# Input order, norm order and the place of Tanh at the start of a four-layer transformer kernel

**Trace summary.** One profiled execution on the slowest core, in us unless ns is written; L12 is line 12 of the kernel. 1 busy time (PEld: TensorE's weight loads), 2 busy tenths in 40 slices (PEclk: granted clock), 3 DMA queues, 4 the chain that ended last, 5 costly groups with the idle time before them and its releaser, 6 DMA issues.

```text
span 796.3 us, 11372 instructions
## 1 busy us (share of the span) xinstructions
PE 690.1 (87%) x3536; PEld 435.6 (55%) x3536; DVE 481.5 (60%) x1330; ACT 354.7 (45%) x934; POOL 341.5 (43%) x600
## 2 busy tenths in 40 slices
PE   1989999999999999999988999986877678732798
PEld 1445555555555555555556777764544446631577
DVE  2456576675756757657586566662466656546933
ACT  1366555566555664656454455543534332000122
POOL 4646465474655746537355465634233232100000
PEclk9999999999999999999999999998999987555799
DMA  8810000000000000000000000030000000000003
GB/s 275 280 44 1 1 0 1 1 1 2 1 1 0 1 2 1 1 2 0 1 1 1 2 1 2 1 106 1 1 1 0 1 1 0 1 0 0 0 1 106
DMA packets 17802, 16.79 MB, mean 21 GB/s; under 512 B 4049, under 2 KB 16849, under 8 KB 17745
## 3 DMA queue, kind: packets, MB, share of 16 engines
q1 hardware_dynamic: 16736, 15.55, 6.1%
q10 hardware_dynamic: 1008, 0.53, 0.2%
HBM read 13.99 MB, written 2.10 MB: 20 GB/s over the span
## 4 chain that ended last, share of the span: by engine, by line
PE 79%; DVE 10%; issue 4%; ACT 2%; POOL 2%; DMA 1%; POOLq 0%; SPq 0%; DVEq 0%; ACTq 0%
PE bank L1795 17%; PE bank L1856 8%; PE bank L1882 7%; PE bank L1864 7%; PE bank L1087 5%; PE bank L1891 4%; PE bank L961 3%; PE bank L1843 3%; PE bank L1150 2%; PE bank L987 2%; PE bank L1237 2%; PE bank L1012 2%; PE bank L1272 2%; PE bank L1246 2%; PE bank L972 2%
## 5 line engine op out<-in xcount | busy, mean ns | idle before, releaser
L1795 PE MATMUL bank<-arena 128*128 128x512 f32 x256 | 124.6, 611 | 3.8 <-ACT arena L1649 2.6
L1379 POOL TENSOR_TENSOR rnorm<-sumsq,half 128x8 f32<-128x8 f32 x48 | 80.0, 1668 | 4.0
L1795 PEld LDWEIGHTS bank<-arena 128*128 128x128 f32 x256 | 44.4, 192 | 54.7 <-issue 48.2
L1384 POOL TENSOR_SCALAR probs<-probs,recip_a 128x512 f32<-128x512 f32 x64 | 44.7, 706 | 68.3 <-DVE recip_a L1522 66.9
L1856 PE MATMUL bank<-arena 64*128 64x512 f32 x256 | 72.3, 641 | 1.9 <-ACT arena L1665 1.0
L1384 POOL TENSOR_SCALAR scores<-scores,recip_a 128x512 f32<-128x512 f32 x64 | 43.9, 693 | 62.8 <-DVE recip_a L1522 60.7
L1683 ACT ACTIVATE scores<-scores,negmax 128x512 f32<-128x512 f32 x64 | 45.7, 714 | 55.4 <-DVE negmax L1515 55.4
L1683 ACT ACTIVATE probs<-probs,negmax 128x512 f32<-128x512 f32 x64 | 45.8, 721 | 54.4 <-DVE negmax L1515 54.4
L1882 PE MATMUL bank<-probsT,arena 128*64 128x256 f32 x512 | 62.3, 385 | 1.8 <-ACT hT_all L1673 1.1
L1515 DVE CUSTOM_DVE_ANT_0 scores<-bank,mask_row 128x512 f32<-128x512 f32 x64 | 41.5, 685 | 31.3 <-PE bank L1856 18.9
L1504 DVE TENSOR_TENSOR arena<-bank,rnorm 128x512 f32<-128x512 f32 x48 | 33.1, 690 | 38.1 <-POOL rnorm L1379 36.3
(11 more groups left out here) (215 smaller groups left out, 1464.2 us busy)
## 6 DMA issues: line engine op xcount, KB each, us to landing
head_tab<-in_head_weights SPq DMA_DIRECT2D x1, 3072.0 KB
c_all<-in_ctx SPq DMA_DIRECT2D x4, 512.0 KB, 10.4
x_all<-in_x SPq DMA_DIRECT2D x4, 512.0 KB, 10.9
head_tab<-in_L_ffn_experts SPq DMA_DIRECT2D x1, 2048.0 KB, 8.4
out<-x_all SPq DMA_DIRECT2D x8, 256.0 KB, 2.1
arena<-in_L_xattn_Wkv SPq DMA_DIRECT2D x2, 512.0 KB, 10.1
h_all<-in_L_xattn_Wq SPq DMA_DIRECT2D x1, 512.0 KB, 11.0
h_all<-in_L_xattn_Wo SPq DMA_DIRECT2D x1, 512.0 KB, 14.4
```

What stands on the lines that cost most here:

```text
L1379: pool_.tensor_tensor(rnorm[:, i, :], sumsq[:, i, :], half[:, 0:HA], ALU.pow).then_inc(a_rn, 1)
L1384: pool_.tensor_scalar(tile, tile, recip_a[:, at:at + 1], 1.0, ALU.mult, ALU.mult).then_inc(a_sc, 1)
L1795: last = pe_.matmul(banks[bank][:, :], xT_a[:, k, P * t:P * t + P], w[:, k, :], start=k == 0, stop=k == ND - 1)
```

**Starting point.**

- time, median of 3 runs: 802.92 us (798.65 to 803.46)
- the profiled execution: its time: 798.25 us
- the profiled execution: its span: 796.3 us
- PE busy (share of span): 690.1 us (87%)
- DVE busy: 481.5 us (60%)
- ACT busy: 354.7 us (45%)
- POOL busy: 341.5 us (43%)
- chain that ended last, PE: 79%
- chain that ended last, DVE: 10%
- chain that ended last, DMA: 1%

**Computes.**

```python
# x, ctx_1024: (8, 256, 256) float32
def _L0_xattn_ref(x, latents, mask, ...):
    x = layer_norm(x, ln_x_w, ln_x_b)
    latents = layer_norm(latents, ln_l_w, ln_l_b)
    q = latents @ Wq
    kv_input = jnp.concatenate([x, latents], axis=1)
    k, v = jnp.split(kv_input @ Wkv, 2, axis=-1)
    ...                                   # to 8 heads of 64
    q = l2norm(q) * q_scale
    k = l2norm(k) * k_scale
    sim = jnp.einsum('bhid,bhjd->bhij', q, k) * 8.0
    sim = jnp.where(full_mask, sim, max_neg)
    out = softmax(sim) @ v
    return layer_norm(out @ Wo, ln_o_w, ln_o_b)

x = x + jnp.tanh(g_xattn[0]) * _L0_xattn_ref(ctx_1024, _layernorm(x), mask_BxS2_bk0, ...)
x = x + jnp.tanh(g_ffn[0])   * _L0_ffn_ref(_layernorm(x), ...)
x = x + jnp.tanh(g_xattn[1]) * _L1_xattn_ref(_layernorm(x), ctx_1024, ctx_1024, ...)
x = x + jnp.tanh(g_ffn[1])   * _L1_ffn_ref(_layernorm(x), ...)
```

**Change tried.** The inputs come in five parts: batch 0, batch 1, and then three pairs. The first layer's weights follow batch 0, and the output weights follow batch 1, where they followed batches 0 and 1 and batches 2 and 3. DVE takes the norm of batch 0 ahead of the statistics of batch 1. ACT waits for the gates alone and takes their Tanh as its first activation; the other four small loads (head scales, two output norm rows, mask) are issued by ACT only after that.

```diff
-SMALL = 6
+SMALL = 4
+PARTS = ((0, 1), (1, 2), (2, 4), (4, 6), (6, 8))
...
-            for i in range(4):
-                sp.dma_start(c_all[:, 4 * i:4 * i + 4, :], c_v[:, 4 * i:4 * i + 4, :]).then_inc(c_in[i], 16)
-                sp.dma_start(x_all[:, 4 * i:4 * i + 4, :], x_v[:, 4 * i:4 * i + 4, :]).then_inc(x_in[i], 16)
+            for i, (at, end) in enumerate(PARTS):
+                cut = slice(NT * at, NT * end)
+                sp.dma_start(c_all[:, cut, :], c_v[:, cut, :]).then_inc(c_in[i], 16)
+                sp.dma_start(x_all[:, cut, :], x_v[:, cut, :]).then_inc(x_in[i], 16)
...
             def stats(b):
-                dve.wait_ge(c_in[b // 2], 16)
-                dve.wait_ge(x_in[b // 2], 16)
+                part = [at <= b < end for at, end in PARTS].index(True)
+                dve.wait_ge(c_in[part], 16)
+                dve.wait_ge(x_in[part], 16)
...
             stats(0)
+            norm(0)
             stats(1)
-            norm(0)
             dve.wait_ge(small_in, SMALL * 16)
...
-            small = [(gates[:, 0:2], row(io["g_xattn"])), (gates[:, 2:4], row(io["g_ffn"])),
-                     (qk_cols[:, :], io["qk_cols"]),
+            act.dma_start(gates[:, 0:2], row(io["g_xattn"])).then_inc(gates_in, 16)
+            act.dma_start(gates[:, 2:4], row(io["g_ffn"])).then_inc(gates_in, 16)
+            small = [(qk_cols[:, :], io["qk_cols"]),
                      (ln_o[:, 0, :], row(io[pre + "ln_o_w"])), (ln_o[:, 1, :], row(io[pre + "ln_o_b"])),
                      (mask8[:, :, :], io["mask_BxS2_bk0"].unsqueeze(0).broadcast_to([P, B, S]))]
-            for dst, src in small:
-                act.dma_start(dst, src).then_inc(small_in, 16)
...
+            act.wait_ge(gates_in, 32)
+            act_.activation(gates[:, :], gates[:, :], ACT.Tanh).then_inc(gates_ready, 1)
+            for dst, src in small:
+                act.dma_start(dst, src).then_inc(small_in, 16)
             act.wait_ge(cols_in, 16)
             copy_xT(0)
-            act.wait_ge(small_in, SMALL * 16)
-            act_.activation(gates[:, :], gates[:, :], ACT.Tanh).then_inc(gates_ready, 1)
```

More of the change, by code:

```diff
@@ L267, in build @@
         y_e = probs[:, :, :].rearrange("p s (a n) -> p s a n", n=D)
-        x_in = [sem(f"x_in{i}") for i in range(4)]
-        c_in = [sem(f"c_in{i}") for i in range(4)]
+        x_in = [sem(f"x_in{i}") for i in range(len(PARTS))]
+        c_in = [sem(f"c_in{i}") for i in range(len(PARTS))]
         wk_in = sem("wk_in"); wq_in = sem("wq_in"); wv_in = sem("wv_in"); cols_in = sem("cols_in")
-        w2_in = sem("w2_in"); small_in = sem("small_in")
+        w2_in = sem("w2_in"); gates_in = sem("gates_in"); small_in = sem("small_in")
         out_done = sem("out_done")
```

**Forecast.** Batch 0's unhidden chain of waits from load to first projection was taken to bound the first 20 us. Gains of 1.9 and 1.28 us, summed as 3.2, less 0.7 for the mask, left 2.5: 800.4 us, range 797.0 to 803.0.

**Outcome.** Run time stayed within half a per cent, down by 0.42%.

The changed kernel takes 796.0 us (795.07 to 799.72), the kernel before in the same comparison 799.5 us (798.48 to 803.46), 14 runs of each. The ratio is 0.9958, with a 95% interval of 0.9939 to 0.9978: 3.4 us faster, between 1.8 and 4.9. The three runs ahead of the prediction had a median of 802.92 for the same kernel before. Every kernel here has runs at two levels of time, 3.2 to 4.1 us apart, which differ in the mean clock granted to PE (0.938 or about 0.934), and by their times two of those three runs were at the upper level.

What follows compares the result with a forecast made beforehand.

Steps and rivals of the forecast that it cites:

- the late mask: DVE and POOL head norms: mask issued at about 10.7, DVE past it at 19 to 23; 0.7 us counted lost, up to 2.8.
- the halved first load: Start of batch 0: 1 MB of c and x needed 6.47 us, a tiny load 2.6; half the difference, 1.9 us, gained.
- the early table load: ACT before its copies: 1.28 us leaves the chain, released by the gates at about 7.7 and over near 9.0.
- The norm's new place: DVE, batch 0: gives nothing by itself, since DVE was idle then; only keeps DVE from waiting for batch 1.
- Whether the gain reaches the end: After the first projection: PE leads the rest of the chain, so most of the 3.2 us should reach the end.

**Why the prediction missed its range, and which of its steps held.**

The forecast was a gain of 2.5 us, from 802.92 to 800.4, in a range of 797.0 to 803.0. Measured were a gain of 3.4 us (1.8 to 4.9) and 796.0 us, below the range. Two steps failed: the base of 802.92 us, which lay 3.4 us above the median of 14 runs, and the 0.7 us counted as lost to the late mask, where nothing was lost. The two gains that the forecast added up, the halved first load and the early table load, were there. Step by step:

**The main cause is two waits taken out of batch 0's start: a shorter wait for the first load, and no table load between ACT's input and its first copy.** PE begins to project 3.51 us earlier (15.55 us instead of 19.06), and this was the forecast's mechanism. With the loads and the order changed alone, PE begins to project 1.67 us earlier than before; with Tanh first and the small loads late alone, 1.49 us earlier. At equal granted clocks the two halves are worth 2.6 to 2.7 and 1.4 to 1.8 us of the kernel's time, the whole 3.6 to 3.7: the halves add up to 4.0 to 4.5, so the split of the time between them is known to about 1 us only.

**The halved load, forecast 1.9 us.** The statistics of batch 0 begin 2.25 us earlier (5.62 instead of 7.87). With the small loads all issued at the start as before, halving gave 1.7 and 2.0 us in two kernels (6.18 and 5.83 instead of 7.87), so the size was right to a few tenths. The remaining 0.2 us may belong to the four small loads that are now issued late; with the inputs in pairs of batches, too, their late issue went with statistics 0.21 us earlier (7.66). Single executions with the same loads differ by about 0.35, so this is not settled. In the kernel's time nothing shows of it: the changed kernel with the four small loads at the start again took 795.4 us (one run) and 798.6 (four runs), against 795.5 and 799.3 at the same clocks. The Trainium skill, "DMA: Bandwidth & Descriptors", section "Queues, rings and completion order", says that each DMA engine takes turns between the queues that have work; a gain of 0.2 us would agree with that in sign, but the runs do not show it beyond their scatter.

**The table load, forecast 1.28 us.** Measured 1.27: between the first four transposes and ACT's first copy, 1.36 us stood before (15.62 to 16.98) and 0.09 after (13.38 to 13.47), by the start of the transposes plus their 1.10. Its time was told wrongly, without harm: it does not wait for the gates, but runs at 2.21 us, and only Tanh waits, until 6.71. That Tanh as the first function would load a set without the later ones did not happen: one table load of 1283 ns is in the trace before and after. The Trainium skill, "ScalarE: Activation LUTs", section "Table sets: the hidden batching unit", puts exp and tanh in one set, and the trace agrees. Its section "What ACT_TABLE_LOAD costs" adds some 1380 ns of drain to each switch to another set. Here it is the first load of a kernel and no switch: in the kernel before, the first activation began 0.01 us after it, and taking the load off this path gave 1.27 us, so no drain shows.

**The norm's new place, forecast to give nothing by itself but to keep DVE from waiting for batch 1.** The second half held. With only this order undone, DVE waited 5.71 us for batch 1, PE began at 20.00 instead of 15.55, and the ratio to before was 0.9986 (0.9964 to 1.0009); at equal clocks 2.8 to 3.1 of the 3.6 to 3.7 us were lost. With the old loads the new order was not run alone: that it gives nothing there is read from the trace before, where DVE had both statistics done and waited 1.60 us for POOL's root.

**The failed term: the late mask, counted as a loss of 0.7 us.** It cost nothing. Forecast were an issue at 10.7 and DVE past it between 19 and 23, with the head sum wanted at 20.3. The mask was issued at 8.13 (the gates landed near 6.7, not 7.7, and the table load did not stand behind them), took 8.2 us, the low end of the forecast, and was in at 16.3, before DVE asked at 16.39. (Before, it had stood behind six loads of its queue; the forecast counted five.) That it came just in time is luck, but it did not matter: with Tanh first and the small loads late alone, DVE waited 2.99 us for it, and the head sum then waited 4.54 us more for ACT. In the changed kernel the head sum waited 3.27 us for ACT. Without that 0.7 the sum is 3.2 us.

**The failed base, 3.4 of the 4.4 us.** 802.92 was a median of three runs at 798.65, 802.92 and 803.46; the profiled execution, from which all the rows came, took 798.25. Fourteen runs gave 799.5. The forecast gain taken from 799.5 gives 797.0, the edge of the range; with 3.2 us it gives 796.3. Most of the miss of 4.4 us is this base (3.4), the rest the gain (1.0): 0.7 for the mask and some 0.3 for a first load that gained more than 1.9. How far the medians lie apart is also chance. They depend on how many runs fall at each level: 9 of the 14 of the kernel before were at the lower times here, and 11 of 30 in the later comparison, whose median was 802.71. The changed kernel's own upper level, 799.3 us, lies inside the range.

**Whether the gain reaches the end.** Mostly, as forecast: in the traces before and after, both at the same mean clock (0.938), it is 3.51 us at the first projection, 3.34 at the first matmul of the scores and 3.1 at the end.

**What to carry to other kernels.**

Where the first tile goes alone through every engine, load first only what that tile needs, and place nothing that waits for a later load ahead of its work in any engine's order: the split and the order are one change. Give ScalarE a cheap first activation whose function shares the later ones' table, and its table load leaves the critical path. Before forecasting a time, look at how the few base runs lie: if they stand at two levels, forecast the difference, and set the range across both levels.

**What the runs showed of the hardware that was not expected.**

**PE's slow beginning differed from trace to trace.** The first four to seven projections start some 0.85 us apart (the very first gap is 0.98), the others 0.43. In the chain of waits the same 24 matmuls took 12.28 us before, 12.44 after, 12.85 with loads and order changed alone, 13.12 with Tanh first and the small loads late alone, 13.54 with the norm's order undone, and 12.55 with the four small loads first again. The views print a granted clock of 1.00 for these stretches, but the traces' first record of the clock, at 1.00, stands only at 22.6, 19.4, 22.1, 22.8, 26.0 and 19.8 us (in the same order), in each trace where the pace changes. What was granted ahead of it is not recorded; half the pace is what the lower level, 1.2 GHz, would give. The slow beginning accounts for why the two kernels with one half each, 1.67 and 1.49 us ahead at the first projection, were only 1.09 and 0.65 us ahead at the scores: their 24 matmuls took 0.57 and 0.84 us longer. The Trainium skill, "TensorE: Matmul & The Clock Gate", section "What's actually happening", says that the number of slow matmuls at a start differs between runs of one kernel; the traces would agree, but each is of another kernel, so they do not show it for one.

**The two levels of time part at one place that can be seen.** The kernel with loads and order alone was profiled at a mean clock of 0.934, the changed kernel at 0.938. Chain of waits of the changed kernel, right after PE had been idle:

```profile
54.05 0.66 PE bank L1846 x4
54.70 1.88 PE bank L1885 x16
```

The same two pieces with loads and order alone:

```profile
56.30 1.12 PE bank L1846 x4
57.41 2.97 PE bank L1885 x16
```

Busy time by stretch of the kernel with loads and order alone (the granted clock is the number behind POOL):

```profile
55.00:56.00 1.00, 0.00 (x0) 0.00 (x0) 0.45 (x1) 0.00 (x0) 0.91 (x2) 1.00 0.00 0
56.00:57.00 1.00, 0.70 (x4) 0.71 (x4) 1.00 (x4) 0.12 (x1) 0.98 (x2) 0.59 0.00 0
57.00:58.00 1.00, 1.00 (x6) 0.48 (x7) 0.62 (x3) 1.00 (x3) 0.01 (x1) 0.50 0.00 0
58.00:59.00 1.00, 1.00 (x8) 0.52 (x6) 0.25 (x2) 1.00 (x4) 0.68 (x1) 0.50 0.02 8
```

and of the changed kernel over the same work:

```profile
54.00:55.00 1.00, 0.95 (x8) 0.72 (x10) 1.00 (x3) 0.37 (x1) 0.73 (x2) 1.00 0.00 0
55.00:56.00 1.00, 1.00 (x14) 0.64 (x12) 0.37 (x3) 1.00 (x4) 0.26 (x1) 1.00 0.00 0
```

In both, PE had been idle for 2.3 us just before, and so it had in the other four traces. In one the granted clock then falls to 0.50, which is 1.2 GHz of 2.4, and the two pieces take 4.09 us; in the other it stays at 1.00, and they take 2.54. That is 1.55 of the 3.2 to 4.1 us between the levels. Two further profiled executions at 0.934, those with Tanh first and the small loads late alone and with the norm's order undone, show a long second piece too, 3.18 and 3.54 us; the two further ones at 0.938, of the kernel before and of the one with the four small loads first again, show 1.88 in it. The same instructions can be followed through the traces. Those with loads and order alone run 2.25 us behind the changed kernel's until 56 us, 3.8 us behind from there to 530 us, and 5.2 us at the end. So nothing is lost between 60 and 530 us, and 1.4 us more is lost behind it, where the clock goes down and up in every trace: between 548 and 754 us it stands at 0.50 for some 99 us in each trace at 0.938, and for some 102 us in each at 0.934. The three traces at 0.934 also have the three slowest beginnings (12.85 to 13.54 us for the 24 matmuls, against 12.28 to 12.55). With one trace for each kernel this may belong to the kernels and not to the level. What decides in one execution whether the clock falls is open; every kernel had both levels.
